# Writing the eight pieces of empty rows from GpSimd, one per expert step, instead of from SyncE in one piece

### What does this kernel compute?

```python
x = layernorm(x + attention(x))
logits = x @ Wr + br
pr, idx = top_k(logits, 2)
w = softmax(pr)
for e in range(8):
    h = silu(x @ W1[e] + b1[e]) * (x @ W2[e] + b2[e])
    y = y + (h @ W3[e] + b3[e]) * weight_of(e)
out = layernorm(x + y)
```

### What was edited?

SyncE's stream loses `end_rows`, the eight writes that stood ahead of the load of step 40. GpSimd does one of them in each of the steps 33 to 40, ahead of that step's scatter. What is written, and the wait for all eight ahead of the load of step 47, stay.

```diff
 @block.sync
-            def end_rows():
-
-                sp.wait_ge(s["pad_steps"], 3)
-                for e in range(E):
-                    row = sp.value_load(pad_i[0:1, e:e + 1], min_val=e * REGION, max_val=e * REGION + T)
-                    sp.dma_start(x_disp[bass.ds(row, P), :], pad_row[:, e, :]).then_inc(s["pad_sent"], 16)
...
                 if not first:
                     sp.wait_ge(s["y_steps"], (j - SLOTS + 1) * 3 + 6)
-                if j == PLACED + 8:
-                    end_rows()
                 if j == EARLY:
                     all_rows_there()
...
 @block.gpsimd
                     if kt == 7:
                         choose(e, uu)
                         exponent(e, uu)
+                if PLACED < j <= PLACED + E:
+                    end_row(j - PLACED - 1)
+
+            def end_row(e):
+
+                if e == 0:
+                    pool.wait_ge(s["pad_steps"], 3)
+                row = pool.value_load(pad_i[0:1, e:e + 1], min_val=e * REGION, max_val=e * REGION + T)
+                nc.gpsimd.dma_start(x_disp[bass.ds(row, P), :], pad_row[:, e, :]).then_inc(s["pad_sent"], 16)
```

### What did one profiled run look like?

One profiled execution on the slowest core, in us unless ns is written; L12 is line 12 of the kernel. 1 busy time (PEld: TensorE's weight loads), 2 busy tenths in 40 slices (PEclk: granted clock), 3 DMA queues, 4 the chain that ended last, 5 costly groups with the idle time before them and its releaser, 6 DMA issues.

```text
span 1139.2 us, 20652 instructions
## 1 busy us (share of the span) xinstructions
PE 1050.0 (92%) x6443; PEld 465.9 (41%) x6443; DVE 908.0 (80%) x2466; ACT 685.6 (60%) x1046; POOL 371.6 (33%) x794
## 2 busy tenths in 40 slices
PE   3589999999999999999999999999999999979980
PEld 2022223333333333333333222222232999979980
DVE  4578888888888889888888888888883777756665
ACT  2016766666667666666666666666669655545544
POOL 5101111333333433333333222223332455523333
PEclk9559999999999999999999999999999999989995
DMA  3861121113212211212221111112003444434436
GB/s 112 210 199 32 33 56 46 37 37 85 53 42 49 67 37 38 74 37 54 52 65 40 39 37 38 38 43 57 11 8 110 153 163 155 157 132 164 154 108 222
DMA packets 57543, 92.40 MB, mean 81 GB/s; under 512 B 12390, under 2 KB 34534, under 8 KB 55126
## 3 DMA queue, kind: packets, MB, share of 16 engines
q1 hardware_dynamic: 50492, 79.38, 25.0%
q0 software_dynamic: 4464, 9.45, 2.6%
q10 hardware_dynamic: 2480, 2.24, 0.7%
HBM read 48.68 MB, written 18.37 MB: 59 GB/s over the span
## 4 chain that ended last, share of the span: by engine, by line
PE 84%; DVE 9%; DMA 2%; issue 2%; SPq 1%; ACT 1%; POOL 1%; ACTq 0%; DVEq 0%
PE block_ps L395 24%; PE acc L420 22%; PE score L409 17%; PE score L550 10%; DVE block_max L759 5%; PE acc L560 2%; PE block_ps L560 2%; PE misc L428 1%; PE misc L386 1%; PE misc L437 1%; PE block_ps L542 1%; DVE stats L1076 1%; DVE probs L1035 1%; DMA spare<-in_xT 1%; DMA k_mem<-k_dram 1%
## 5 line engine op out<-in xcount | busy, mean ns | idle before, releaser
L759 DVE TENSOR_REDUCE block_max<-block_ps 128x1 f32<-128x512 f32 x1024 | 666.2, 683 | 115.7 <-PE block_ps L395 110.6
L663 ACT ACTIVATE probs<-score 128x1024 f32<-128x1024 f32 x512 | 501.4, 1022 | 276.1 <-PE score L409 276.0
L420 PE MATMUL acc<-probs,v_grp 128*9 128x512 f32 x2048 | 268.6, 596 | 0.0
L395 PE MATMUL block_ps<-k_mem,q_mem 72*128 72x512 bf16 x512 | 203.1, 410 | 28.7 <-DMA k_mem<-k_dram 19.2
L395 PE MATMUL block_ps<-spare,q_mem 72*128 72x512 bf16 x512 | 190.4, 384 | 5.1
L409 PE MATMUL score<-q_mem,k_mem 75*128 75x512 bf16 x512 | 154.9, 384 | 0.0
L409 PE MATMUL score<-q_mem,spare 75*128 75x512 bf16 x512 | 151.5, 379 | 0.3 <-ACT probs L663 0.2
L395 PEld LDWEIGHTS block_ps<-k_mem,q_mem 72*128 72x128 bf16 x512 | 48.8, 99 | 229.6 <-DVE block_max L759 203.0
L395 PEld LDWEIGHTS block_ps<-spare,q_mem 72*128 72x128 bf16 x512 | 48.2, 98 | 200.3 <-DVE block_max L759 195.1
L550 PE MATMUL score<-xT_s,k_mem 128*128 128x128 f32 x952 | 120.5, 278 | 2.5 <-issue 2.2
L550 PEld LDWEIGHTS score<-xT_s,k_mem 128*128 128x128 f32 x952 | 113.0, 193 | 5.3 <-issue 4.4
(11 more groups left out here) (170 smaller groups left out, 1022.3 us busy)
## 6 DMA issues: line engine op xcount, KB each, us to landing
k_mem<-wb SPq DMA_DIRECT2D x48, 324.0 KB
q_mem<-q_dram SPq DMA_DIRECT2D x32, 288.0 KB
k_mem<-k_dram SPq DMA_DIRECT2D x48, 192.0 KB
spare<-k_dram SPq DMA_DIRECT2D x48, 192.0 KB
x_s<-x_disp SPq DMA_DIRECT2D x71, 65.0 KB
spare<-y_disp SPq DMA_DIRECT2D x8, 512.0 KB, 6.9
q_mem<-wb SPq DMA_DIRECT2D x12, 324.0 KB
x_all<-wb SPq DMA_DIRECT2D x11, 324.0 KB
```

Source lines behind the costliest of these rows:

```text
L395: nc.tensor.matmul(block_ps[n][:, :], q_rows[slot][0:ROWS, q:q + P], k_rows[slot][0:ROWS, h, n * HALF:(n + 1) * HALF], start=True, stop=Tr ...
L420: ins = nc.tensor.matmul(acc[32 * h:32 * h + VW, :], v_grp[slot][:, kt, h, :], probs[:, kt % 2, h, :], start=(kt == 0), stop=(kt == KT - 1 ...
L663: nc.scalar.activation(probs[:, kt % 2, 2 * pr:2 * pr + 2, :], score[pr][:, :, :], ACT.Exp, scale=SCALE).then_inc(exp_done[pr], 1)
L759: nc.vector.tensor_reduce(block_max[:, odd, i % 2, i // 2:i // 2 + 1], block_ps[i % 2][:, :], AX.X, ALU.max).then_inc(s["max_done"], 1)
```

### How fast was the old version?

| | before |
|---|---|
| time, median of 3 | 1139.47 us (1139.25 to 1139.66) |
| the profiled execution: own time, span | 1140.91 us, 1139.2 us |
| TensorE matmuls busy | 1050.0 us, 92% |
| VectorE busy | 908.0 us, 80% |
| ScalarE busy | 685.6 us, 60% |
| GpSimd busy | 371.6 us, 33% |
| chain that ended last, TensorE's share | 84% |
| mean granted clock, share of full speed | 0.958 |

### What was expected?

The prediction took TensorE's stream of expert steps, 2.79 us apart, to bound the kernel where the change acts. Its sum was 1139.47 - 9.45 + 0.2 = 1130.2 us, range 1128.6 to 1132.5.

### What happened to the run time?

Run time went down by 0.66%.

| | before | after |
|---|---|---|
| time, median | 1139.36 us (1138.22 to 1139.66) | 1131.67 us (1130.78 to 1132.22) |
| the profiled execution: own time, span | 1140.91 us, 1139.2 us | 1131.19 us, 1129.6 us |
| TensorE matmuls busy | 1050.0 us, 92% | 1045.2 us, 93% |
| GpSimd busy | 371.6 us, 33% | 376.3 us, 33% |

The change made the kernel faster: ratio 0.9934, 95% interval 0.9916 to 0.9951, which is 7.7 us of the medians. A second comparison (the last experiment) gave 1130.74 against 1139.90 us, 9.2 us, ratio 0.9930 (0.9910 to 0.9949).

What follows compares the result with a forecast made beforehand.

Steps and rivals of the forecast that it cites:

- three steps of TensorE: Transposes from 997.89 to 1015.71 us, around load 40: 17.82 us before, 8.37 us at the 2.79 us pitch.
- a price of 0.2 us: Added to the forecast time for the new writes' traffic beside the loads, put at 0.1 to 0.3 us in all.
- SyncE's stream was what held the loads up: Eight row writes ahead of the loads of step 40 take SyncE 8.04 us; TensorE waits 0.40 and 6.12 us.
- waits and slow restart together: In TensorE's three steps around load 40, weight waits and slower running after the long one: 9.45 us go.
- GpSimd's issues fit its gap: Before each scatter GpSimd idles 1.89 us; a 1.14 us write plus 0.3 us read fits or overruns by tenths.
- the added traffic: GpSimd's writes moving beside the loads cost 0.1 to 0.3 us in all.
- The strongest way to no gain: GpSimd issues take near 4 us each, load 47 waits for the last write: about 1139.5 us; within 0.2% had 0.03.
- a broken prefetch: At load 40 SyncE's in-order stream, spending 8.04 us on eight writes, delays weight loads; TensorE waits 0.40 and 6.12 us.

Runs made afterwards that it cites:

- the last experiment: The changed kernel run again without edit, beside the kernel before on one chip: 1130.74 us against 1139.90 us, ratio 0.9930.

### Why was the prediction right?

The forecast was 1130.2 us, with a gain of 9.45 us from three steps of TensorE and a price of 0.2 us. Measured were 1131.67 us and, in a second comparison, 1130.74 us.

The main cause of the outcome: the eight row writes cost SyncE 8 us of its own time, SyncE had almost none to spare, and TensorE starved for the weights that SyncE loads. The loads of a step took SyncE some 2.7 us when nothing disturbed it, and 2.9 us on average, in a TensorE pitch of 2.79 us. With two reads in each of eight steps of SyncE added to the changed kernel and no transfer with them, the kernel took 1138.87 us, beside 1130.74 us without them and 1139.90 us before.

- That SyncE's stream was what held the loads up, and not traffic: right. When SyncE issued eight writes with 1/128 of the bytes at the old place, and GpSimd the real ones, the kernel took 1143.00 us, 3.4 us more than before, with one wait of 8.54 us for weights.
- That 9.45 us go, waits and slow restart together: right in size, and that it came out to the last digit in the first pair of traces, where the stretch shrank from 17.82 to 8.37 us, is in part luck. Of it 6.78 us were the transpose that waited for the load behind the writes and 2.10 us the restart at a granted clock of 0.50. The other 0.57 us, with a wait of 0.40 us, the prediction also put down to the writes, but SyncE had issued that load 1.8 us before they began, and in the second trace of the change the same step lost 0.74 us. There the stretch shrank by 8.3 us. The difference of the medians was 7.7 us in one comparison and 9.2 us in the other, with intervals that hold 9.45 us only at the edge of the first (5.6 to 9.6 us) and well inside the second (5.8 to 10.3 us). The prediction had no term for single late steps of 0.3 to 0.8 us, which the traces before and after have, most of them at other places each time; whether they are what keeps the medians below 9.45 us was not shown.
- That GpSimd's issues fit its gap: right, with room. A write took 0.57 us where 1.14 had been taken from a larger write, its read mostly hid behind the scatter ahead of it, and about 1.2 us of idle time stayed. The last of them went out at 1011.55 us, and the load that needs all eight was issued at 1018.11 us. Even all eight in one piece on GpSimd took 1134.03 us, with one wait of 2.59 us of VectorE for a scatter.
- That the added traffic costs 0.1 to 0.3 us: left open. While GpSimd wrote, one trace of the change shows pitches of 2.79 us up to the last two steps, which lost 0.5 us, the other has two steps that lose 1.2 us, the first with a wait of 0.58 us for weights. Such late steps also stand where nothing is written, so that they can't be put down to the writes.
- The strongest way to no gain, near 4 us for each issue by GpSimd: did not occur; in one piece they were some 1.3 us apart.

What the prediction did not say, and what decides how far it carries, is why SyncE's eight writes in one piece were paid nearly in full. I had read it as a broken prefetch with some 2 us of slack, and expected that the same writes, one per step, would be free on SyncE too. They were not: that took 1136.02 us. In two pieces of four they took 1139.32 us, no less than in one. Spreading alone buys less than half of the gain, as it spares the long wait and the slow restart; the rest needs another engine.

The reads are a large part of SyncE's work. Its two table reads per load, in the kernel after (durations min/median/max in ns), come to 0.9 us of its 2.7 at their medians:

```profile
L345 SPq TENSOR_LOAD <-step_i x71: 262/268/696, 875.2 to 1083.1; - x71
...
L346 SPq TENSOR_LOAD <-step_i x71: 262/633/767, 876.1 to 1083.7; - x71
```

The Trainium skill's page "DMA: Bandwidth & Descriptors", section "Latency and other measured facts", gives such a load a floor of about 600 ns. In this trace the second of two has a median near that, 633 ns, but both have loads of 262 ns, and the measurement decides: it is no floor here.

### What carries over to other kernels?

An engine that only issues transfers can be the second bottleneck without a busy share in the profile: take the distance between its repeated issues in a stretch where it is late, the mean over many steps as well as the shortest, and compare it with the pitch of the engine that it feeds. If the two are close, expect, as here, that work on it is not absorbed by prefetch depth and not by spreading, and move it to an engine with idle time in every step. And measure a loss by the pitch of the steps, not by the waits, which in one kernel here, for weights, were at most 0.41 us each in a stretch that lost 5.7 us.

### What did the runs show of the hardware?

- Reading one number into a register took SyncE 0.26 to 0.81 us, and two such reads, each with its range check but without any transfer, stretched its step from 2.7 to 3.8 us.
- The issue of a write of one row took SyncE 0.26 us, that of 128 rows 0.33 us. Reads included, eight took 9.12 us against 8.04 us, as the reads took 0.48 us at the median in the first case and 0.27 us in the second.
- All 79 weight loads, in eight traces, whose issue took SyncE 0.9 to 1.9 us instead of 0.50 us overlapped with a transfer of 16 KB of instructions; the cause was not tried.
- Behind a wait of TensorE of 3.06 us, which ended at 999.55 us, the granted clock was 0.69 over the 5 us from 1000.00. In the kernel before, behind 6.12 us, it was 0.50 at first and 1.00 again 5 us after the restart.
- GpSimd's write of 128 rows took 0.54 to 0.62 us of the engine, less than its scatter of 128 rows at 0.96 us. In the first trace of the change seven of the eight began with no gap behind the scatter ahead of them, and in one piece the writes were 0.57 to 1.14 us apart from end to start.
